# The rotary gain of q moved from one VectorE instruction to eight ScalarE instructions, in a fused decoder layer

### Which function is being tuned?

```python
def apply_rope(x, inv_freq):
    angle = jnp.arange(seq_len)[:, None] * inv_freq[None, :]
    sin, cos = jnp.sin(angle)[None, :, None, :], jnp.cos(angle)[None, :, None, :]
    x1, x2 = x[..., ::2], x[..., 1::2]
    return jnp.concatenate([x1 * cos - x2 * sin, x1 * sin + x2 * cos], axis=-1)
...
q, k = apply_rope(q, inv_freq), apply_rope(k, inv_freq)
scores = jnp.einsum('bshd,bstd->bsht', q, k) / jnp.sqrt(HD)      # heads against heads, one token
attn = jnp.einsum('bsht,bstd->bshd', jax.nn.softmax(scores), v).reshape(b, s, 256) @ wo.T
x = layernorm(x + attn)
x = layernorm(x + wkv(time_decay, time_first, k=x, v=ctx))
x = layernorm(x + bitlinear(silu(bitlinear(x, w1)) * bitlinear(x, w2), w3))
```

### What was edited?

`copy_q` leaves VectorE. On ScalarE it is eight instructions a tile, one for each frequency: 32 elements of each partition (16 heads x 2 halves, every eighth element), scaled by that frequency's column of `turn_gain`. The calls of all engines stand in a new order; their number stays, but for the matmuls that keep TensorE warm (one more at the start, four fewer at the end).

```diff
         @block.scalar
+            def copy_q(k):
+
+                if k.t == 0:
+                    act.wait_ge(consts, N_CONST)
+                    act.wait_ge(rope_ready, 5)
+                act.wait_ge(q_projected, k.t + 1)
+                wait(act, q_turned, k.t - 1)
+                bank = ps_c if k.t < EARLY else ps_qkv
+                src = bank[:, 0:C].rearrange("p (h a i) -> p h a i", a=2, i=HH)
+                dst = q_tok[k.slot][:, :, 0:HD].rearrange("p h (a i) -> p h a i", i=HH)
+                for i in range(HH):
+                    last = fn(dst[:, :, :, i], src[:, :, :, i], ACT.Copy, scale=turn_gain[:, i:i + 1])
+                last.then_inc(q_copied, 1)
...
+            copy_q(T[0])
+            copy_q(T[1])
             copy_v(T[0])
             exp_scores(T[0], 0)
             exp_scores(T[0], 1)
...
         @block.vector
-            def copy_q(k):
-
-                if k.t == 0:
-                    dve.wait_ge(consts, N_CONST)
-                dve.wait_ge(q_projected, k.t + 1)
-                bank = ps_c if k.t < EARLY else ps_qkv
-                v.tensor_tensor(q_tok[k.slot][:, :, 0:HD].rearrange("p h (a i) -> p h a i", i=HH),
-                                bank[:, 0:C].rearrange("p (h a i) -> p h a i", a=2, i=HH),
-                                turn_gain[:].unsqueeze(1).unsqueeze(1).broadcast_to([P, HEADS, 2, HH]),
-                                ALU.mult).then_inc(q_copied, 1)
-
```

An example of the new order, on TensorE in the middle:

```diff
             score(T[3], 1)
+            weigh_v(T[2])
             turn_k(T[1])
-            weigh_v(T[2])
             turn_v(T[4])
             project_q(T[5])
             turn_attn(T[2])
             shift(T[3])
             project_out(T[2])
             project_kv(T[5])
+            mask_scores(T[4])
+            score(T[4], 0)
             weigh_v(T[3])
-            mask_scores(T[4])
             turn_y(T[1])
-            score(T[4], 0)
             score(T[4], 1)
```

More of the change, by code:

```diff
@@ L725, in _ @@
             weigh_v(T[7])
-            turn_v(T[9])
+            turn_k(T[6])
+            turn_xq(T[4])
             turn_hq(T[2])
-            turn_k(T[6])
+            project_q(T[10])
+            up(T[4], 0)
+            turn_attn(T[7])
             shift(T[8])
[L730 to L733, removed]
             down(T[2])
@@ L807, in _ @@
             turn_attn(T[12])
+            turn_hq(T[5])
+            project_out(T[12])
             down(T[5])
-            project_out(T[12])
             shift(T[13])
             up(T[8], 0)
-            turn_v(T[14])
             weigh_v(T[13])
             mask_scores(T[14])
+            score(T[14], 0)
             up(T[8], 1)
-            score(T[14], 0)
+            turn_v(T[14])
+            score(T[14], 1)
             turn_y(T[11])
-            score(T[14], 1)
+            turn_attn(T[13])
+            project_q(T[15])
+            turn_k(T[12])
             turn_xq(T[9])
-            turn_k(T[12])
-            project_q(T[15])
-            turn_attn(T[13])
             turn_hq(T[6])
+            project_out(T[13])
+            shift(T[14])
             up(T[9], 0)
-            shift(T[14])
-            project_out(T[13])
             project_kv(T[15])
@@ L849, in _ @@
             turn_k(T[14])
-            keep_warm_late(3)
[L851 to L854, removed]
-            keep_warm_late(2)
-            up(T[11], 1)
-            keep_warm_late(3)
[L858 to L885, removed]
+            up(T[11], 0)
+            keep_warm_late(1)
+            turn_attn(T[15])
+            keep_warm_late(1)
+            project_out(T[15])
+            keep_warm_late(1)
+            up(T[11], 1)
+            down(T[7])
+            keep_warm_late(1)
+            turn_hq(T[8])
+            turn_xq(T[12])
+            keep_warm_late(2)
+            down(T[8])
+            up(T[12], 0)
+            keep_warm_late(1)
+            turn_y(T[14])
+            keep_warm_late(3)
+            up(T[12], 1)
+            turn_k(T[15])
+            turn_hq(T[9])
+            keep_warm_late(4)
+            down(T[9])
+            turn_xq(T[13])
+            keep_warm_late(4)
+            up(T[13], 0)
+            keep_warm_late(2)
+            turn_hq(T[10])
+            up(T[13], 1)
+            keep_warm_late(4)
+            down(T[10])
+            turn_y(T[15])
+            turn_xq(T[14])
+            turn_hq(T[11])
+            up(T[14], 0)
+            down(T[11])
+            keep_warm_late(3)
             up(T[14], 1)
@@ L1025, in _ @@
             exp_scores(T[1], 0)
+            exp_scores(T[1], 1)
+            copy_v(T[2])
+            copy_q(T[3])
+            layernorm(T[0], 0)
+            exp_k(T[0])
             u_gain_exp()
[L1027 to L1030, removed]
             copy_attn(T[1])
@@ L1088, in _ @@
             now_from_past(T[4])
+            copy_up(T[2], 0)
             layernorm(T[3], 1)
+            copy_q(T[8])
+            tanh_gate(T[2], 1)
+            copy_up(T[2], 1)
             scale_x(T[3])
-            tanh_gate(T[2], 1)
             scale_h(T[1])
@@ L1113, in _ @@
             copy_v(T[9])
+            copy_xq(T[4])
+            exp_k(T[6])
             copy_hq(T[2])
-            exp_k(T[6])
-            copy_xq(T[4])
+            copy_q(T[10])
             copy_attn(T[7])
+            now_from_past(T[6])
             exp_scores(T[8], 1)
-            now_from_past(T[6])
             exp_scores(T[8], 0)
+            tanh_gate(T[4], 0)
+            layernorm(T[5], 1)
+            scale_h(T[3])
             copy_up(T[4], 0)
-            tanh_gate(T[4], 0)
-            scale_h(T[3])
             whole_h(T[3])
-            layernorm(T[5], 1)
             copy_hq(T[3])
@@ L1229, in _ @@
+            exp_scores(T[15], 1)
+            exp_scores(T[15], 0)
+            tanh_gate(T[10], 1)
             layernorm(T[12], 1)
-            exp_scores(T[15], 0)
-            exp_scores(T[15], 1)
-            layernorm(T[1], 2)
             copy_up(T[10], 1)
-            tanh_gate(T[10], 1)
+            copy_hq(T[7])
             layernorm(T[14], 0)
+            copy_xq(T[11])
+            exp_k(T[14])
+            tanh_gate(T[11], 0)
+            copy_up(T[11], 0)
+            copy_attn(T[15])
@@ L1248, in _ @@
+            copy_xq(T[12])
             copy_up(T[11], 1)
-            scale_h(T[10])
-            copy_xq(T[12])
-            copy_hq(T[8])
             tanh_gate(T[12], 0)
+            layernorm(T[15], 0)
             copy_up(T[12], 0)
             scale_x(T[13])
-            layernorm(T[15], 0)
+            scale_h(T[10])
+            copy_up(T[12], 1)
             tanh_gate(T[12], 1)
+            exp_k(T[15])
             copy_hq(T[9])
+            now_from_past(T[15])
+            layernorm(T[14], 1)
@@ L1440, in _ @@
             cross_terms(T[3])
+            inv_std(T[4], 0)
+            divide(T[3])
             whole_x(T[2])
-            divide(T[3])
-            inv_std(T[4], 0)
+            hidden(T[1], 0)
             ffn_scales(T[2])
@@ L1507, in _ @@
             cross_terms(T[9])
+            inv_std(T[8], 1)
+            ffn_scales(T[7])
+            divide(T[9])
+            inv_std(T[10], 0)
+            ffn_scales(T[8])
+            hidden(T[6], 1)
             whole_x(T[7])
-            divide(T[9])
-            inv_std(T[8], 1)
-            inv_std(T[10], 0)
-            hidden(T[6], 1)
             hidden(T[6], 0)
@@ L1575, in _ @@
             whole_h_late(T[9])
[L1576 removed]
+            hidden(T[11], 1)
+            hidden(T[11], 0)
+            hidden(T[12], 0)
             whole_x(T[13])
[L1578 to L1580 removed]
             weigh_past(T[15])
             inv_std(T[14], 1)
[L1583 removed]
+            ffn_scales(T[13])
+            whole_h_late(T[10])
             add_now(T[15])
@@ L2004, in _ @@
             mean_var(T[4], 1)
-            q_to_dmajor(T[8])
-            scan(T[5])
-            copy_q(T[9])
-            floor_h(T[2])
-            gate_up(T[3], 0)
-            recip_h(T[2])
-            scale_of_out(T[1])
-            residual(T[6], 0)
+            moments(T[0], 2)
+            gate_up(T[3], 0)
+            scan(T[5])
+            floor_h(T[2])
+            residual(T[6], 0)
+            recip_h(T[2])
+            q_to_dmajor(T[8])
+            moments(T[6], 0)
             amax_of_x(T[4])
-            moments(T[6], 0)
+            scale_of_h(T[2])
+            floor_x(T[4])
             recip_den(T[5])
-            floor_x(T[4])
-            scale_of_h(T[2])
             mean_var(T[6], 0)
-            scale_of_out(T[2])
-            recip_x(T[4])
             kv_to_dmajor(T[9])
             residual(T[1], 2)
+            q_to_dmajor(T[9])
+            recip_x(T[4])
+            residual(T[5], 1)
             gate_up(T[3], 1)
-            residual(T[5], 1)
             max_quads(T[8])
+            heads_to_tokens(T[7])
             max_rows(T[8])
+            recip_sums(T[7])
+            moments(T[5], 1)
+            mean_var(T[5], 1)
             max_low_part(T[8])
-            heads_to_tokens(T[7])
```

(221 more changed lines are left out.)

527 lines of the change are left out of this document (233 added, 294 removed).

### What does the profiler show before the change?

The page is one execution under the profiler, slowest core; times in us unless marked ns, Lnnn a source line. Parts: engine busy times, 40 slices in busy tenths (PEclk is TensorE's granted clock), DMA queues, the critical chain, the costliest instruction groups (busy, mean ns, idle before and its releaser), DMA issues. The chain is left out here.

```text
span 229.4 us, 7538 instructions
## 1 busy us (share of the span) xinstructions
PE 197.8 (86%) x2845; PEld 129.5 (56%) x2850; DVE 199.6 (87%) x547; ACT 160.7 (70%) x338; POOL 172.7 (75%) x306
## 2 busy tenths in 40 slices
PE   7789989697979898989899999998988688867861
PEld 2456756565566757576767666675656544433520
DVE  4766778979899999999999999999999978879665
ACT  3238445746768769679769585979788997868970
POOL 5001135869969798866895979897899999999894
PEclk9999999979999999999999999999999999999999
DMA  6999870000000000000000000000000100000125
GB/s 201 315 353 335 250 219 14 0 4 3 1 3 3 1 3 3 0 3 3 4 1 4 3 0 3 0 7 0 4 3 0 50 0 1 3 23 0 46 71 185
DMA packets 11396, 12.17 MB, mean 53 GB/s; under 512 B 1305, under 2 KB 10585, under 8 KB 11361
## 3 DMA queue, kind: packets, MB, share of 16 engines
q1 hardware_dynamic: 11200, 11.67, 16.1%
q10 hardware_dynamic: 160, 0.03, 0.1%
HBM read 9.60 MB, written 2.10 MB: 51 GB/s over the span
## 5 line engine op out<-in xcount | busy, mean ns | idle before, releaser
L1350 POOL TENSOR_TENSOR rstd<-mv,minus_half 128x1 f32<-128x1 f32 x48 | 28.1, 589 | 12.6 <-DVE mv L1761 12.6
L455 PE MATMUL ps_qkv<-wqkv,xT 128*128 128x512 f32 x64 | 31.5, 614 | 0.2
L1370 POOL TENSOR_TENSOR hid<-gate,up_s 128x352 f32<-128x352 f32 x32 | 29.6, 934 | 1.0 <-ACT up_s L988 0.9
L965 ACT ACTIVATE x_res<-x_res,nmr,rstd 128x256 f32<-128x256 f32 x41 | 24.3, 599 | 8.1 <-POOL nmr L1355 7.8
L1361 POOL TENSOR_TENSOR attn<-o_tok,o_rec 128x256 f32<-128x256 f32 x16 | 10.7, 671 | 25.0 <-DVE o_rec L1737 25.0
L983 ACT ACTIVATE th<-ps_a,half_gate 128x352 f32<-128x352 f32 x32 | 17.8, 555 | 8.5 <-PE ps_b L579 8.1
L1321 POOL TENSOR_TENSOR frac<-state,now 128x512 f32<-128x512 f32 x16 | 18.9, 1181 | 6.0 <-DVE state L1776 4.1
L1707 DVE TRANSPOSE_TENSOR_REDUCE quad_max<-ps_s 128x32 f32<-128x1024 f32 x16 | 19.8, 1235 | 3.6 <-PE ps_s L491 3.4
L491 PEld LDWEIGHTS ps_s<-qD,kvD 16*64 16x64 f32 x1024 | 17.9, 132 | 8.6 <-issue 6.9
L491 PE MATMUL ps_s<-qD,kvD 16*64 16x64 f32 x1024 | 22.2, 223 | 0.6 <-PE ps_s L491 0.6
L938 ACT ACTIVATE probs<-ps_s 128x512 f32<-128x512 f32 x32 | 18.3, 595 | 5.2 <-PE ps_s L507 5.0
(11 more groups left out here) (123 smaller groups left out, 532.2 us busy)
## 6 DMA issues: line engine op xcount, KB each, us to landing
xT<-xT_in SPq DMA_DIRECT2D x16, 128.0 KB, 4.5
x_res<-x_in SPq DMA_DIRECT2D x16, 128.0 KB, 3.3
ctxT<-ctxT_in SPq DMA_DIRECT2D x16, 128.0 KB, 4.1
out<-x_res SPq DMA_DIRECT2D x16, 128.0 KB, 1.7
w_raw<-w_in SPq DMA_DIRECT2D x2, 704.0 KB, 7.6
wqkv<-wqkv_in SPq DMA_DIRECT2D x2, 384.0 KB, 4.0
w_raw<-w_in SPq DMA_DIRECT2D x1, 640.0 KB, 8.1
wo<-wo_in SPq DMA_DIRECT2D x1, 256.0 KB, 4.6
```

Of the source, the lines that this page charges most:

```text
L455: last = mm(ps_qkv[:], xT[k.t][:, h, :], wqkv[:, h, C:3 * C], start=h == 0, stop=h == 1)
L965: fn(x_ln[i][k.t][:], x_ln[i][k.t][:], ACT.Identity, bias=nmr[i][:, k.t:k.t + 1], scale=rstd[i][:, k.t:k.t + 1]).then_inc(ln_done[i], 1)
L1350: g.tensor_tensor(rstd[i][:, k.t:k.t + 1], mv[i][:, k.t, 1:2], minus_half[:], ALU.pow).then_inc(rstd_done[i], 1)
L1370: g.tensor_tensor(hid[k.slot][:, cols], gate[k.slot][:, cols], up_s[k.slot][:, cols], ALU.mult).then_inc(hid_done[half], 1)
```

### How long did it take before?

| | |
|---|---|
| runs | 229.58, 230.88, 232.35 us, median 230.88 |
| the profiled execution's own time | 231.17 us |
| its span | 229.4 us, 7538 instructions |
| TensorE busy | 197.8 us (86%) |
| VectorE busy | 199.6 us (87%) |
| ScalarE busy | 160.7 us (70%) |
| GpSimd busy | 172.7 us (75%) |
| granted TensorE clock, mean | 0.992 |

### What happened to the run time?

Run time went up by 1.4%.

| | before | after |
|---|---|---|
| median of 17 runs each | 229.63 us | 235.19 us |
| lowest to highest | 229.47 to 232.48 us | 231.57 to 238.03 us |
| ratio of the times | | 1.0139, 95% interval 1.0093 to 1.0186 |
| the profiled execution's own time | 231.17 us | 232.89 us |
| its span | 229.4 us | 231.0 us |

The ratio compares the executions within 1.5% of the fastest of their kernel, all 17 before and 8 of the changed kernel's 17 (the other nine had mean TensorE clocks of 0.962 to 0.976), so it is smaller than the ratio of the medians (1.024). The kernel became slower by 1.4%, about 3.2 us.

A forecast was written before the change was run, and what follows sets the result against it. The prediction took VectorE as the bound where the change acts: 5.0 us freed there as a ceiling, about a third (1.5 us) remaining after costs elsewhere, so 230.9 - 1.5 = 229.4 us, range 225 to 236.

The forecast's parts named there:

- the first term: VectorE from tile 4 on: removing twelve q copies of 0.416 us frees 5.0 us, taken as a ceiling.
- The second term: Costs on ScalarE, TensorE and the first tile, partly hidden by the new order; about a third of the ceiling remains.
- VectorE sets the pace, and taking q's copy off it frees 5.0 us there, a third of which remains.: Between 60 and 160 us VectorE is busy 19.57 of 20 us; of 5.0 us freed, 1.5 us remain.
- Eight small instructions cost ScalarE 1.5 to 2.1 us a tile.: ScalarE, each tile's q copy: eight instructions at 0.18 to 0.26 us each, about 3 us per 20 us.
- ScalarE gets nearly as full as VectorE, up to 19.4 of 20, and becomes the bound only above 20.: ScalarE's full slices rise to 17.4 to 19.4 of 20 us, against VectorE at 18.9.
- q's copy is ready 1.4 us later, and TensorE waits.: q's bank is free about 1.4 us later for the k and v projection, where TensorE already waited 2.0 us.
- The first tile's path starts about a microsecond later.: Start of the kernel: the first tile's path starts about a microsecond later, counted against the gain.
- The new order hides part.: The new order of calls hides part of the costs set against the 5.0 us; no separate size given.
- Slower if each small instruction costs 0.3 us.: ScalarE: 2.4 us per tile brings full slices above 20 of 20, time near 235 us; slower by over 1%: 0.30.

### Why was the prediction wrong?

The changed kernel is slower by 1.4% (ratio 1.0139, 1.0093 to 1.0186), because q's copy, split into eight small ScalarE instructions, holds ScalarE about 1.0 us longer a tile than one instruction would (1.36 against 0.36 us to the start of the next one; 15.0 us more busy time over 16 tiles). With one instruction in their place, which leaves out seven of the eight factors, and nothing else changed the ratio was 0.9973, which makes the eight cost 3.8 us; the clock doesn't explain it, since at mean clocks of 0.994 and 0.995 the two kernels took 227.9 and 231.6 us. The forecast was 229.4 us, 0.6% faster. The range of 225 to 236 us held the median of 235.19 us; the direction was wrong.

The forecast was a sum: 5.0 us freed on VectorE, less 3.5 us for all that stands against it, leaves 1.5 us. The step that failed is the first term. With the cheapest form of the move, one ScalarE instruction, 0.6 us were gained (0.9973, between 1.6 us gained and 0.4 us lost) in the new order and 0.4 us in the old one. The second term, which was set as two thirds of the first and not added up from its parts, came out close: 3.8 us for eight instructions over one. Together they make the 3.2 us of loss in place of 1.5 us of gain.

- *VectorE sets the pace, and taking q's copy off it frees 5.0 us there, a third of which remains.* The work did go: VectorE's busy time fell from 199.6 to 195.0 us, by less than 16 copies of 0.416 us (6.7 us), as each overlapped its neighbours and held the engine for only about 0.33 us. So the twelve copies had freed some 12 x 0.33 = 4.0 us, an estimate, and not 5.0. But little of it became time: less work turned into idle time while VectorE waited for its inputs, though it had been busy 98% of these stretches. Where a gain can be seen is in the executions at the highest clocks: the new order with one instruction took 227.9 us at 0.994, the old order with one instruction 229.4 to 229.6 us at 0.993 to 0.995, like the kernel before in most of its executions (229.5 us). In the other executions of the new order lower clocks took that gain back. Nor was the freed time worth nothing in every order: with the copy on VectorE the new order took 1.0198, so there the move was worth up to 5.2 us, of which the copies' untuned places and lower clocks are a part that wasn't measured.
- *Eight small instructions cost ScalarE 1.5 to 2.1 us a tile.* Nearly right: they last 1.54 to 1.59 us, but the next instruction starts after 1.36 us, and ScalarE's busy time rose by 21.2 / 16 = 1.33 us a tile. The Trainium skill, ScalarE: Activation LUTs, section "What ACT_TABLE_LOAD costs", gives an instruction with an immediate scale 186 ns plus 0.833 ns an element, 93 ns more for a scale read from a column, and about 93 ns of overlap between neighbours. By that one of 32 elements takes 306 ns, an estimate. The trace agrees for a source in SBUF (311 ns) and shows 340 ns from PSUM, where the overlap is larger (340 - 174 = 166 ns).
- *ScalarE gets nearly as full as VectorE, up to 19.4 of 20, and becomes the bound only above 20.* The load was right (18.97 of 20 from 80 us, 18.83 from 160 us), the condition not. The queue behind the eight was named as one of the costs, but a slower kernel was expected only from a full ScalarE, and it came well short of that. ScalarE's idle time lies in short waits between calls in a fixed order, and other engines wait for its exponentials, norms and PSUM copies, so 1.0 us more in one piece costs before the engine is full: its share of the chain of work that ended last was 17%, against 6% with one instruction. Of the 15.0 us of work that the eight add over one, 3.8 us came out as time.
- *q's copy is ready 1.4 us later, and TensorE waits.* It came about 1.56 - 0.42 = 1.1 us later, and in the changed kernel's chain the k, v projection does follow q's copy directly in six of the twelve tiles from tile 4 on. But a release after the first 0.45 us, with ScalarE then held by six instructions that nobody needs, gave 1.0194 (1.0114 to 1.0275). So in the new order the held engine is enough for the loss; the share of the later data isn't measured.
- *The first tile's path starts about a microsecond later.* It didn't: the first transposition of q, which follows its copy, started at 8.9 us, and at 9.0 us before.
- *The new order hides part.* Right: with the old order on every engine the eight instructions took 243.46 us, ratio 1.0602, with TensorE waiting 9.4 us for q's copy before the k, v projection, where the changed kernel has 1.9 us. In the old order eight cost (1.0602 - 0.9982) x 229.6 = 14.2 us more than one. How much of that is late q and how much held ScalarE wasn't tried.
- *Slower if each small instruction costs 0.3 us.* The time did come out near the 235 us named for this case, but at 0.174 us each and with ScalarE below 20 of 20, so this condition was not the one that mattered, and the nearness is luck.

The strongest rival, that the new order lets TensorE's clock fall more often, can explain only a part. At a mean clock of 0.995 the changed kernel took 231.6 us, against 229.5 us in most executions before at 0.989 to 1.0, so about 2 of the 3.2 us remain, and the rest goes with its lower clocks (0.982 to 0.989 in the other compared executions). Warming matmuls in its waits between 42 and 72 us only moved the falls, and the ratio stayed at 1.0145; what would end them wasn't found. Whether the new order is itself a loss is open: with the copy back on VectorE it took 1.0198, but the copies' places in VectorE's list were chosen from a trace and not tuned, its clocks were 0.970 to 0.974, and with one instruction on ScalarE the same order is level with before.

### What carries over to other kernels?

Moving work off the busiest engine pays only what its inputs let it use; ask which wait takes the place of the freed time, and try the cheapest form of the move first. One strided instruction that becomes eight pays a fixed time again with each (here 1.36 us against 0.36 us to the next start, for the same 256 elements), and in a pipeline with fixed orders a held engine can cost time before it is full: here 3.8 us with ScalarE busy 79% in all. A recorded duration can also be more than the engine gets back, since neighbours overlap. When a change comes with a new order, measure each form of the change in both orders: the new order was worth 10.6 us with eight instructions on ScalarE, nothing with one there, and was no gain with the copy on VectorE.

### What did the runs show of the hardware?

- TensorE's granted clock sat at half (1.2 of 2.4 GHz) for some 3.5 to 7.5 us at a time, in every profile but one before the last work was done. Several of these stretches came after waits: in the changed kernel TensorE was busy 2.31 of the 4 us before 68 us. But with the early release the clock fell at 144 and at 181.5 us after it had been busy 2.86 and 2.97 of 3.5 us, the run with filled waits had a fall at 37.5 us, and the one with one instruction in the old order stood at half from 52.5 to 60 us, after TensorE had been busy 94% of the 3.5 us before. Filling the waits moved the fall and did not end it.
- The time goes with the clock in one and the same kernel: with one instruction in the new order it took 227.9 us in executions with a mean granted clock of 0.994, and 230.2 to 230.9 us in those with 0.978 to 0.982. The mean doesn't fix it alone: the kernel before took 229.5 us at 0.989 and 231.1 us at 0.992. Differences of one per cent between single runs therefore say nothing, and the comparison needs several.
- Small ScalarE instructions follow each other faster from PSUM, reading every eighth element, than from SBUF, reading neighbouring ones, although each is recorded as longer: 0.174 us apart at 340 ns each, against (1.37 - 0.31) / 5 = 0.212 us apart at 311 ns. Which of the two differences matters wasn't tried.
- VectorE's instructions overlap as well: a copy recorded with 0.42 us held the engine for 0.33 us to the start of the next.
